# A two-layer attention kernel: new orders of all engines, and a set-up with the first inputs ahead

### Which function is being tuned?

```python
def mha(q_in, kv_in, ...):             # 16 heads of 16
    q, k, v = projections + biases
    p = softmax(q @ k.T / 4 + bias)    # relative-position bias, causal in SA, none in XA
    return (p @ v) @ w_out + b_out

x = layernorm(x + mha(x, ctx)) * gamma + beta      # XA
e = ctx + mha(ln(ctx), ln(ctx))                    # ENC
e = e + relu(ln(e) @ ff1 + b) @ ff2 + b            # feed-forward A, 256 -> 1024 -> 256
y = x + mha(ln(x), ln(x))                          # SA, causal
y = y + mha(ln(y), e)                              # CA
y = y + relu(ln(y) @ ff1 + b) @ ff2 + b            # feed-forward B
```

### Which lines change?

All five orders are replaced, and with them some lags (`q.XA`, `k.XA` go from 0 to 1, `pv.CA.0` from 2 to 3). In the set-up the loads of the first inputs stand directly ahead of the first matrices in SyncE's queue; the output matrices, the lines, the rows, the tables and the feed-forward weights (now one load for each layer) are issued ahead of later matrices. The relative-position inputs are loaded by ScalarE's queue. The value-bias products move from the start of TensorE's program to just before its first `mb` or `mx`, and their additions on VectorE likewise. Eight memsets move from VectorE to GpSimd.

```diff
 PE_ORDER = """
-    mx.SA.2/2 et.ff/2 pv.CA.1/3 f1.A.1/2 mb.SA.0/2 mx.SA.0/2 f1.A.0/2 o.CA.0/3 mt.SA/2 o.CA.1/3 st.SA.0/2 f2.A/2
-    yt.ff/3 st.SA.1/2 v.XA/1 f1.B.0/3 mx.XA.0/1 mem/2 f1.B.1/3 mx.XA.1/1 k.CA/2 pv.SA.0/2 st.SA.2/2 f1.B.3/3
-    f1.B.2/3 mt.XA/1 pv.SA.1/2 st.XA.0/1 et.ENC/1 o.SA.0/2 o.SA.1/2 st.XA.1/1 pv.XA.0/1 k.ENC/1 q.ENC/1 yt.CA/2
-    pv.XA.1/1 mb.ENC.0/1 mx.ENC.0/1 o.XA.0/1 q.CA/2 o.XA.1/1 mt.ENC/1 v.ENC/1 st.ENC.0/1 f2.B.1/3 mb.CA.1/2
-    mx.CA.1/2 f2.B.0/3 mb.CA.0/2 mx.CA.0/2 yt.SA/1 pv.ENC.0/1 v.CA/2 mt.CA/2 k.SA/1 st.CA.1/2 o.ENC/1 q.SA/1
-    st.CA.0/2 q.XA/0 k.XA/0 mb.SA.1/1 mx.SA.1/1 pv.CA.0/2 v.SA/1 mb.SA.2/1
+    v.SA/2 mb.SA.1/2 mx.SA.1/2 et.ff/2 q.XA/1 k.XA/1 mb.SA.0/2 mx.SA.0/2 pv.CA.0/3 f1.A.0/2 mb.SA.2/2 mx.SA.2/2
+    f1.A.1/2 et.ENC/1 pv.CA.1/3 mt.SA/2 o.CA.0/3 st.SA.0/2 o.CA.1/3 k.ENC/1 q.ENC/1 st.SA.1/2 f2.A/2 mx.XA.0/1
+    v.XA/1 yt.ff/3 pv.SA.0/2 st.SA.2/2 v.ENC/1 f1.B.0/3 mx.XA.1/1 f1.B.3/3 mem/2 pv.SA.1/2 mb.ENC.0/1 mx.ENC.0/1
+    mt.XA/1 o.SA.0/2 f1.B.2/3 st.XA.0/1 mt.ENC/1 o.SA.1/2 k.CA/2 st.XA.1/1 f1.B.1/3 yt.CA/2 pv.XA.0/1 pv.XA.1/1
+    st.ENC.0/1 q.CA/2 o.XA.0/1 o.XA.1/1 v.CA/2 mb.CA.1/2 mx.CA.1/2 f2.B.0/3 mb.CA.0/2 mx.CA.0/2 pv.ENC.0/1
+    f2.B.1/3 mt.CA/2 yt.SA/1 st.CA.0/2 o.ENC/1 k.SA/1 st.CA.1/2 q.SA/1
 """
 SP_ORDER = """
-    ldC/1 w.o.XA/1 ldX/1 w.q.CA/2 w.v.ENC/1 w.v.CA/2 w.o.ENC/1 w.k.SA/1 w.q.SA/1 store/3 ldXT/0 ldCT/0 w.q.XA/0
-    w.k.XA/0 w.v.SA/1 w.o.CA/2 w.v.XA/0 w.k.CA/1 w.o.SA/1 w.k.ENC/0 w.q.ENC/0
+    ldC/1 w.o.CA/3 ldCT/1 ldXT/1 w.k.ENC/1 w.q.ENC/1 w.v.XA/1 w.v.ENC/1 w.o.SA/2 w.k.CA/2 ldX/1 w.q.CA/2
+    w.o.XA/1 w.v.CA/2 w.o.ENC/1 w.k.SA/1 w.q.SA/1 w.v.SA/1 store/3 w.q.XA/0 w.k.XA/0
 """
...
 # SyncE
-            for r in range(3):
-                sp.dma_start(rel_sb[:, r, 0, :], rel_up[r]).then_inc(toep, 16)
-                sp.dma_start(rel_sb[:, r, 1, :], rel_down[r]).then_inc(toep, 16)
...
+            def ahead_of_matrix(n):
+                if n == 0:
+                    load_first("ldXT", XT, x_t)
+                elif n == 1:
+                    load_first("ldCT", CT, ctxt_t)
+                elif n == 2:
+                    load_first("ldC", C, ctxt)
+                elif n == 4:
+                    load_first("ldX", X, x)
+                    for a in range(4):
+                        sp.dma_start(wo[:, a].rearrange("p c n -> p (c n)"), wm[:, 4 * a + 3]).then_inc(wo_loaded, 16)
+                    sp.wait_ge(built, 6)
+                    for r in range(3):
+                        sp.dma_start(lines[r], line[r][0:H]).then_inc(lines_out, 16)
+                        sp.dma_start(lines_back[r], line_back[r][H:2 * H]).then_inc(lines_out, 16)
+                    sp.dma_start(row_sb[:].rearrange("p r d -> p (r d)"),
+                                 bass.AP(rows.tensor, 0, [[0, P], [1, len(ROWS) * D]])).then_inc(rows_loaded, 16)
+                elif n == 6:
+                    tables(ENC)
+                elif n == 8:
+                    tables(SA)
+                elif n == 10:
+                    feed_forward(0)
+                elif n == 12:
+                    tables(CA)
+                elif n == 14:
+                    feed_forward(1)
...
 # TensorE, in the loop's body
+                    if kind in ("mb", "mx") and not biases_begun:
+                        value_biases()
+                        biases_begun.append(s)
...
 # VectorE, in the loop's body
+                    if kind in ("mx", "pv", "st", "o") and not biases_added:
+                        value_biases()
+                        biases_added.append(s)
...
 # GpSimd
+            for a in range(4):
+                nc.gpsimd.memset(V[a][:], 1.0).then_inc(ones_made, 1)
+                nc.gpsimd.memset(NM[a][:], 0.0).then_inc(zeroed, 1)
             pool.wait_ge(ident_made, 3)
-            pool.wait_ge(bo_added, 4)
```

More of the change, by code:

```diff
@@ L97 @@
+    st.ENC.0/1 q.CA/2 o.XA.0/1 o.XA.1/1 v.CA/2 mb.CA.1/2 mx.CA.1/2 f2.B.0/3 mb.CA.0/2 mx.CA.0/2 pv.ENC.0/1
+    f2.B.1/3 mt.CA/2 yt.SA/1 st.CA.0/2 o.ENC/1 k.SA/1 st.CA.1/2 q.SA/1
 """
 ACT_ORDER = """
-    et.ff/2 f1.A.1/2 mt.SA/2 f1.A.0/2 yt.ff/3 st.SA.0.0/2 v.XA/1 st.SA.1.0/2 st.SA.0.1/2 f1.B.0/3 mem/2
-    st.SA.1.1/2 k.CA/2 f1.B.1/3 st.SA.2.1/2 st.SA.2.0/2 mt.XA/1 f1.B.2/3 f1.B.3/3 st.XA.0.0/1 st.XA.0.1/1
-    et.ENC/1 st.XA.1.0/1 st.XA.1.1/1 k.ENC/1 q.ENC/1 qr.ENC/1 yt.CA/2 q.CA/2 qr.CA/2 mt.ENC/1 v.ENC/1
@@ L102 @@
-    st.ENC.0.1/1 st.ENC.0.0/1 yt.SA/1 v.CA/2 mt.CA/2 k.SA/1 q.SA/1 qr.SA/1 st.CA.1.0/2 st.CA.0.1/2 st.CA.0.0/2
-    st.CA.1.1/2 q.XA/0 k.XA/0 qr.XA/0 v.SA/1
+    q.SA/2 qr.SA/2 v.SA/2 st.CA.0.0/3 st.CA.1.0/3 st.CA.1.1/3 et.ff/2 k.XA/1 q.XA/1 f1.A.0/2 f1.A.1/2 qr.XA/1
+    mt.SA/2 et.ENC/1 q.ENC/1 st.SA.0.1/2 st.SA.0.0/2 k.ENC/1 st.SA.1.1/2 st.SA.1.0/2 v.XA/1 qr.ENC/1 yt.ff/3
+    v.ENC/1 st.SA.2.1/2 st.SA.2.0/2 mem/2 f1.B.3/3 f1.B.0/3 mt.XA/1 st.XA.0.1/1 st.XA.0.0/1 f1.B.2/3 k.CA/2
+    st.XA.1.1/1 mt.ENC/1 st.XA.1.0/1 f1.B.1/3 yt.CA/2 q.CA/2 qr.CA/2 st.ENC.0.1/1 st.ENC.0.0/1 v.CA/2 mt.CA/2
@@ L104 @@
+    yt.SA/1 st.CA.0.1/2 k.SA/1
 """
 DVE_ORDER = """
[L106 to L110, removed]
@@ L111 @@
-    ln.E2/1 st.CA.0.1/2 st.CA.0.0/2 nx.E2/1 mx.SA.1.0/1 mx.SA.1.1/1 pv.CA.0/2
+    kr.SA/2 ln.E1/1 mx.SA.1.1/2 mx.SA.1.0/2 nx.E1/1 mx.SA.0.1/2 mx.SA.0.0/2 pv.CA.0/3 mx.SA.2.0/2 mx.SA.2.1/2
+    pv.CA.1/3 kr.XA/1 st.SA.0.0/2 st.SA.0.1/2 o.CA/3 ln.D3/3 st.SA.1.1/2 st.SA.1.0/2 nx.D3/3 kr.ENC/1
+    mx.XA.0.1/1 f2.A/2 mx.XA.0.0/1 st.SA.2.1/2 st.SA.2.0/2 pv.SA.0/2 mx.XA.1.0/1 mx.XA.1.1/1 mx.ENC.0.1/1
+    mx.ENC.0.0/1 pv.SA.1/2 o.SA/2 ln.D2/2 nx.D2/2 pv.XA.0/1 pv.XA.1/1 st.ENC.0.0/1 kr.CA/2 st.ENC.0.1/1 o.XA/1
@@ L112 @@
+    ln.L0/1 mx.CA.1.0/2 nx.L0/1 mx.CA.1.1/2 f2.B.0/3 mx.CA.0.0/2 ln.D1/1 mx.CA.0.1/2 nx.D1/1 pv.ENC.0/1 f2.B.1/3
+    st.CA.0.0/2 st.CA.0.1/2 o.ENC/1 ln.E2/1 st.CA.1.1/2 nx.E2/1 st.CA.1.0/2
 """
 POOL_ORDER = """
-    ln.D3/3 add.dec_ff2/3 ln.E1/1 add.sa_bo/2 add.xa_bo/1 ln.D2/2 ln.L0/1 add.enc_bo/1 affine/1 ln.D1/1 ln.E2/1
-    add.enc_ff2/1 add.ca_bo/2
+    ln.E1/1 ln.D3/3 add.sa_bo/2 add.dec_ff2/3 add.xa_bo/1 add.enc_bo/1 ln.D2/2 ln.L0/1 add.ca_bo/2 affine/1
+    ln.D1/1 ln.E2/1 add.enc_ff2/1
@@ L374, in build @@
                      for slot in range(N_RING)]
-        wo_loaded, cols_loaded, ff_loaded = sem("wo_loaded"), sem("cols_loaded"), sem("ff_loaded")
+        wo_loaded, cols_loaded, ff_loaded, rows_loaded = sem("wo_loaded"), sem("cols_loaded"), sem("ff_loaded"), sem("rows_loaded")
+        ones_made = sem("ones_made")
         built, lines_out, toep = sem("built"), sem("lines_out"), sem("toep")
@@ L382, in build @@
         bk_made, tail_filled = sem("bk_made"), sem("tail_filled")
-        zeroed = sem("zeroed")
+        zeroed, banks_zeroed = sem("zeroed"), sem("banks_zeroed")
         settled = {nc.vector: sem("dve_settled"), nc.gpsimd: sem("pool_settled"), nc.sync: sem("sp_settled"),
@@ L506, in build @@
                      QR[SA][0:2 * H].rearrange("h c n -> h (c n)")[:, 0:LINE]]
-        N_ZEROED = 8 + N_GP
         wo = HIDB[:].rearrange("p v n -> p (v n)").rearrange("p (a c n) -> p a c n", a=4, c=KC)
@@ L520, in _, with load_first @@
         def _(sp):
-            for r in range(3):
-                sp.dma_start(rel_sb[:, r, 0, :], rel_up[r]).then_inc(toep, 16)
-                sp.dma_start(rel_sb[:, r, 1, :], rel_down[r]).then_inc(toep, 16)
             early = [("ldXT",), ("ldCT",), ("ldC",), ("ldX",)]
             nb0 = bass.ds(0, 1)
-            for (kind,), to, of_ in zip(early, (XT, CT, C, X), (x_t, ctxt_t, ctxt, x)):
+            def load_first(kind, to, of_):
                 done = loaded[kind]["sem"][SP_LAG[kind,]]
@@ L534, in _, with feed_forward @@
                     sp.dma_start(to[:], of_[nb0].rearrange("b (c p) k -> p (b c) k", p=P)).then_inc(done, 16)
+            def ahead_of_matrix(n):
[25 more added lines that the diff above has]
+                    feed_forward(1)
+            def feed_forward(e):
+                sp.dma_start(ff1_sb[:, e].rearrange("p c n -> p (c n)"), wff1[:, e]).then_inc(ff_loaded, 16)
+                sp.dma_start(ff2_sb[:, e].rearrange("p c n -> p (c n)"), wff2[:, e]).then_inc(ff_loaded, 16)
             def tables(a):
@@ L547, in tables @@
                     tk_in[a], 16)
-            ahead_of = {4: ENC, 6: SA, 8: CA}
             n_matrix = [0]
@@ L557, in body @@
                         slot = matrix_slot(*s[1:])
-                        if n_matrix[0] in ahead_of:
-                            tables(ahead_of[n_matrix[0]])
+                        ahead_of_matrix(n_matrix[0])
                         n_matrix[0] += 1
@@ L596, in _, with value_biases @@
             mm, tr = nc.tensor.matmul, nc.tensor.transpose
[L597 to L602, removed]
-            pe.wait_ge(ident_made, 4)
-            pe.wait_ge(zeroed, N_ZEROED)
+            pe.wait_ge(ident_made, 4)
+            pe.wait_ge(banks_zeroed, N_GP)
+            def value_biases():
+                pe.wait_ge(wo_loaded, 64)
+                for a in range(4):
```

(38 more changed lines are left out.)

### Where does the old version spend its time?

The page is one execution under the profiler, slowest core; times in us unless marked ns, Lnnn a source line. Parts: engine busy times, 40 slices in busy tenths (PEclk is TensorE's granted clock), DMA queues, the critical chain, the costliest instruction groups (busy, mean ns, idle before and its releaser), DMA issues.

```text
span 4713.0 us, 135283 instructions
## 1 busy us (share of the span) xinstructions
PE 4581.8 (97%) x51280; PEld 3334.9 (71%) x51280; DVE 3768.3 (80%) x6266; ACT 2539.6 (54%) x5057; POOL 912.6 (19%) x1287
## 2 busy tenths in 40 slices
PE   6999999999999999999999999999999999999997
PEld 4677777777777777777777777777777777777775
DVE  5888888888888888788888888887888888888884
ACT  3555555555555555555555555555555555555553
POOL 1121121212111211212121112112121221121120
PEclk8999999999999999999999999999999999999998
DMA  5222222222222222222222222222222222222220
GB/s 180 77 68 75 79 68 73 79 63 75 76 66 79 68 72 79 68 73 79 66 75 75 67 76 71 70 79 68 73 79 68 73 77 67 75 72 69 79 69 23
DMA packets 240079, 349.60 MB, mean 74 GB/s; under 512 B 44800, under 2 KB 108064, under 8 KB 239648
## 3 DMA queue, kind: packets, MB, share of 16 engines
q1 hardware_dynamic: 238688, 342.51, 24.6%
q10 hardware_dynamic: 1344, 6.43, 0.4%
HBM read 331.97 MB, written 16.89 MB: 74 GB/s over the span
## 4 chain that ended last, share of the span: by engine, by line
PE 88%; DVE 6%; issue 4%; DMA 0%; POOL 0%; ACT 0%; DVEq 0%; ACTq 0%; POOLq 0%; SPq 0%
PE GP L626 23%; PE GP L618 15%; PE GP L762 10%; PE GP L737 10%; PE SC L692 9%; PE GP L750 7%; PE SC L666 4%; PE SC L686 4%; PE SC L653 3%; PE GP L611 3%; DVE NM_xa L958 2%; DVE PR L969 1%; DVE OB L987 1%; PE GP L725 1%; DVE OB L992 1%
## 5 line engine op out<-in xcount | busy, mean ns | idle before, releaser
L811 ACT ACTIVATE PR<-PR 128x1024 f32<-128x1024 f32 (+2 forms) x768 | 792.2, 1048 | 315.6 <-DVE PR L976 182.8
L626 PE MATMUL GP<-ff_sb,HID 128*128 128x256 f32 (+1 forms) x3072 | 714.2, 386 | 1.7 <-ACT HID L850 1.7
L626 PEld LDWEIGHTS GP<-ff_sb,HID 128*128 128x128 f32 (+1 forms) x3072 | 561.5, 188 | 105.4 <-issue 12.5
L762 PE MATMUL GP<-YTF,ff_sb 128*128 128x256 f32 x2048 | 482.0, 384 | 1.1 <-ACT YTF L794 1.1
L958 DVE TENSOR_REDUCE NM_sa<-SC 128x4 bf16<-128x1024 f32 (+1 forms) x384 | 449.7, 1211 | 34.4 <-PE SC L666 31.3
L850 ACT ACTIVATE HID<-GP,col_sb 128x256 f32<-128x256 f32 (+1 forms) x1024 | 351.3, 424 | 148.7 <-PE GP L762 148.7
L762 PEld LDWEIGHTS GP<-YTF,ff_sb 128*128 128x128 f32 x2048 | 380.0, 191 | 69.9 <-ACT HID L850 20.6
L969 DVE TENSOR_TENSOR PR<-SC,tk_ca 120x1024 f32<-120x1024 f32 x256 | 301.4, 1219 | 116.6 <-PE SC L692 113.7
L969 DVE TENSOR_TENSOR PR<-SC,tk_sa 128x1024 f32<-128x1024 f32 x256 | 301.5, 1219 | 111.8 <-PE SC L692 111.8
L958 DVE TENSOR_REDUCE NM_xa<-SC 128x8 bf16<-128x960 f32 x256 | 284.4, 1152 | 83.6 <-PE SC L666 83.6
L987 DVE STREAM_TRANSPOSE OB<-GP 128x512 f32<-128x512 f32 x448 | 316.2, 706 | 15.9 <-PE GP L737 15.8
(11 more groups left out here) (187 smaller groups left out, 9055.6 us busy)
## 6 DMA issues: line engine op xcount, KB each, us to landing
w_ring<-in_wm SPq DMA_DIRECT2D x1024, 256.0 KB, 2.6
XT<-in_x_t SPq DMA_DIRECT2D x64, 256.0 KB, 2.8
X<-in_x SPq DMA_DIRECT2D x64, 256.0 KB, 2.7
out<-YF SPq DMA_DIRECT2D x64, 256.0 KB, 2.2
CT<-in_ctxt_t SPq DMA_DIRECT2D x64, 120.0 KB, 2.5
C<-in_ctxt SPq DMA_DIRECT2D x64, 120.0 KB, 2.2
ff_sb<-in_wff ACTq DMA_DIRECT2D x2, 2048.0 KB, 10.4
tk_sa<-lines SPq DMA_DIRECT2D x1, 2048.0 KB, 9.6
```

The costliest lines, as they stand in the source:

```text
L626: i = mm(b_[0:nt, D * t:D * (t + 1)], src[:, k, nt * t:nt * (t + 1)], w[:, k, :], start=k == 0, stop=k == n_k - 1)
L762: i = mm(b_[:, n * m:n * (m + 1)], ff1_sb[:, e, k, at:at + P], src[:, k, 0:n], start=k == 0, stop=k == KC - 1)
L811: nc.scalar.activation(dst, src, ACT.Exp).then_inc(p_ready["sem"][ACT_LAG[s]], 1)
```

### How long did it take before?

| | |
|---|---|
| median of 3 executions | 4713.61 us (4711.13 to 4717.07) |
| the profiled execution's own time | 4714.77 us |
| span in the profile | 4713.0 us |
| mean granted TensorE clock | 0.991 |
| TensorE busy | 4581.8 us (97%) |
| VectorE busy | 3768.3 us (80%) |
| ScalarE busy | 2539.6 us (54%) |
| GpSimd busy | 912.6 us (19%) |

### Did it help?

Run time went up by 5.2%.

The changed kernel takes 4962.78 us (4948.56 to 4966.6, 4 runs), the kernel before beside it 4715.34 us: a ratio of 1.052, interval 1.0496 to 1.0543, 247 us slower. Forecast were 4698 us and a gain.

What follows compares the result with a forecast made beforehand. TensorE was taken to bound the kernel, with its multiplications unchanged. From 4713.6 us, 11 gained at the start, 3 given back and 7 gained in the steady part made about 4698 us, 8 times in 10 between 4670 and 4717.

Steps and rivals of the forecast that it cites:

- The kernel is bound by TensorE: Steady part: TensorE idles only 0.8 us in 73, so a new order can win at most some 50 us over the run.
- The steady part gives 7 us: Middle of the run: a tenth of a microsecond gained per batch, as the new order spreads the score steps more evenly.
- The first score step comes near 18 us: Start: first projection near 6 us, first score step near 18 instead of 29.15, held back by masked biases; 11 us gained.
- 3 us are given back: Start: later table and feed-forward loads may stall the steps after the first score step, losing 3 us.
- The strongest way to the other side: Each of 64 batches: VectorE's score pair or transposed result comes late, 0.4 us each, 26 us in all; slower overall 0.09.

### Why was the prediction wrong?

The forecast was 4698 us (4670 to 4717; its terms add up to 4698.6); the kernel took 4963 us, 247 us more than the kernel before. The main cause is two pauses at the head of the loop that run beside each other, so that either alone keeps the loss.

- **TensorE fetches its whole loop anew in every pass.** The instruction queue carried 564 packets of 16 KB where it had carried 33, 9 more for each jump back. The jump back itself took 4.6 us where it had taken 0.2, and TensorE stood some 3.2 us a pass without waiting for any engine (77.5 + 45.4 us in 38 passes). The loop did not grow. It has 1,707 instructions for TensorE, 3 fewer than before, but there are 158 fewer ahead of it, so it touches 8 blocks of 256 and not 7. The kernel before, with 98 idle instructions put ahead of its loop and nothing else changed, went from 4714 to 5097 us, to 564 packets and to a jump of 3.6 us; with 256, a whole block, it took 4736 us with 34 packets and a jump of 0.2 us.
- **XT arrives late.** XT is the transposed input that q.XA, a projection of the first layer, reads early in a pass. The new SyncE order issues its reload behind the context C and the matrix w.o.CA, whose places become free only at the end of a pass, and the new TensorE order wants XT 3 us into the next. While the loop was fetched anew, the pause covered this. With the fetch removed by 122 idle instructions, TensorE waited 2.9 us a pass for XT and the time was 4998 us.
- **Either alone is enough.** With the loop kept on the engine and XT loaded right behind the store, the changed kernel took 4682.9 us, 280 us less. With only XT loaded earlier it took 4938.4 us, with only the loop kept 4998.4. The pauses also bring TensorE's clock down: between 250 and 4500 us it had half the clock for 55 us in the changed kernel, 239 us with XT's wait alone, and at no time with neither.

The steps of the prediction:

- *The kernel is bound by TensorE, and the multiplications stay the same, so the steady part can gain little.* Right as far as it goes: the time without the two pauses is 30 us under the kernel before, and its pass is 0.49 us shorter (71.45 and 71.94), against the 0.1 us that I had put down. The limit was argued from the wrong side, though. I took TensorE's idle 0.8 us of 73 for all that an order can win; the order without the pauses idles more (1.33 us a pass) and still is shorter, as TensorE's busy time fell by 65 us (4581.8 to 4516.4). Busy time depends on the order too; why it fell isn't shown.
- *The steady part gives 7 us.* This step failed, and by its sign. It cost 223 us, 3.72 us in each of 60 passes. I priced the new order by its steps alone. I didn't ask how many instructions stand ahead of the loop, nor when SyncE, which waits for each entry of its list in turn, could issue XT.
- *The first score step comes near 18 us, 11 us gained, and 3 us are given back.* The first projection came at 5.07 us, as forecast, but the score step only at 24.70 and not 18, 4.5 us earlier than before: et.ENC waited until 14.19 us for the encoder's rows, its projections took 3.77 us, and the value biases ran from 19.42 to 24.2 us, with their additions on VectorE behind them. GpSimd's first addition into CF, which it does once a pass, began at 65.72 us and not 72.89, so up to there 7 us were won. They were lost at the second q.XA, which waited 9.34 us for XT, until 80.97: XT was issued at 74.34, behind the tables of CA (63.95 to 68.38) and C, matrices and CT. With XT alone loaded earlier, the next step waited 6.48 us for CT in the same place. The second of these additions began at 152.16 us, before at 147.82. Of the table and feed-forward loads that I had named, the tables took it back, together with the order of SyncE's queue: the second layer's feed-forward weights were issued behind XT, at 75.28. In the first 140 us TensorE did 85.7 us of work, before 87.8. By the two profiles the parts outside the loop take 407 us in the changed kernel (4946.4 less 60 x 75.66) and 397 in the kernel before (4713.0 less 60 x 71.94): 10 us lost where the sum had 8 us gained.
- *The strongest way to the other side: a gap of 0.4 us a pass because VectorE's results come late, 4724 us.* The form was right, a gap in each pass; the size was nine times too small and the cause another. The gap on VectorE exists, 1.33 us a pass for the score maxima NM_ca, but it isn't what costs. GpSimd's addition beside VectorE made the normalisation of X 864 ns long and not 410. With that addition moved and both pauses gone, the wait fell to 0.4 us and the time didn't fall (4686.5 and 4682.9 us), since other waits of 0.2 to 0.5 us came up.

The Trainium skill's page "Runtime: NRT & Kernel Launch", section "Instruction fetch mechanics", states that each engine's instruction memory is refilled in 16 KiB blocks of 256 instructions and holds 2,048 instructions on TensorE, 8 blocks. The packets here are 16,384 bytes each, and 7 blocks stayed where 8 didn't, which agrees if one place is kept for the block that comes next; the 9 packets a pass of the loop in 8 blocks are one more than its blocks. The same section says that a taken branch whose target isn't in the current window of two blocks forces a fetch; by that the kernel before would fetch in each pass, and it fetched nothing between 284 and 4543 us, so for TensorE the measurement decides.

One point stays open. With 158 idle instructions the changed loop begins at the same instruction as in the kernel before and touches 7 blocks, but was still fetched anew (564 packets, 4953 us). It ended 32 instructions ahead of the next block, and with 122, where it ended 68 ahead, it stayed. That suggests that instructions are read past the loop's end, into the next block, and that this calls for one block more. The packets agree: with 158 there are 9 a pass for 7 blocks, two more than the blocks and not one. But the kernel before ends only 29 instructions ahead and stays too. Its last products before the jump have all begun when it jumps, while the changed kernel's jump is ahead of 16 of its weight loads; whether that makes the difference wasn't tried.

### What carries over to other kernels?

When a loop nearly fills an engine's instruction memory, look at the packets of the instruction queue after every change, also one that only shortens the code ahead of the loop: 98 idle instructions there cost one kernel 8%, and 122 gave the other 5% once its late load was mended. When one pause is taken away and the time stays, look for a second that it covered before dropping the theory, and test both together. In an in-order DMA queue, a load whose buffer is free early belongs ahead of entries whose buffers are freed last.

### What did the runs show of the hardware?

- TensorE's loop of 1,710 instructions in 7 blocks of 16 KB made its 59 jumps back with no instruction packet, 0.21 us each; in 8 blocks it took 9 packets a pass, 3.6 us a jump and 6.5 us a pass more.
- Idle semaphore increments on TensorE took some 0.15 us each: in the kernel before the first product began at 15.89 us with 98 of them in front and at 40.28 us with 256.
- A pause of some 3 us a pass can halve the clock for the work behind it: the 8 products of q.XA took 3.78 us after a wait of 2.79, and 1.90 us without one. The kernel before, whose pauses are under 0.3 us, kept 1.00 through the loop, and so did the changed kernel without the two pauses, whose longest wait is 1.33 us.
- VectorE's normalisation of X (128x256, float32) took 0.41 us where no addition of GpSimd's ran beside it. With an addition of 1.26 us placed beside it in each pass the mean over all 128 was 0.86 us and the longest 1.35.
